# The order of the first copies in a projection stage, and of the fills and their waits at the start of an attention stage

**Profile.** One profiled execution on the slowest core, in us unless ns is written; L12 is line 12 of the kernel. 1 busy time (PEld: TensorE's weight loads), 2 busy tenths in 40 slices (PEclk: granted clock), 3 DMA queues, 4 the chain that ended last, 5 costly groups with the idle time before them and its releaser, 6 DMA issues. The chain is left out here.

```text
span 1790.0 us, 42283 instructions
## 1 busy us (share of the span) xinstructions
PE 1551.8 (87%) x13730; PEld 1008.8 (56%) x13730; DVE 1382.9 (77%) x2605; ACT 968.5 (54%) x2369; POOL 606.7 (34%) x416
## 2 busy tenths in 40 slices
PE   4499998998999999999973975899999999996376
PEld 3233333333333333333352874799999999996366
DVE  6799998998999899899654335588888888886522
ACT  4257886887887787788831325244444444442121
POOL 4600000000000000000015332788888888871624
PEclk9679999999999999999985996999999999997589
DMA  3321110011000110011063312011111222215340
GB/s 110 107 65 31 32 32 23 27 32 33 27 25 30 33 32 22 29 32 32 14 187 109 102 40 73 25 48 47 47 47 47 47 47 47 47 35 159 121 116 27
DMA packets 89477, 97.81 MB, mean 55 GB/s; under 512 B 12556, under 2 KB 74121, under 8 KB 89296
## 3 DMA queue, kind: packets, MB, share of 16 engines
q1 hardware_dynamic: 84176, 83.27, 16.5%
q0 software_dynamic: 5120, 12.26, 2.0%
HBM read 40.91 MB, written 31.85 MB: 41 GB/s over the span
## 5 line engine op out<-in xcount | busy, mean ns | idle before, releaser
L600 DVE TENSOR_REDUCE chunk_max<-ps_max 128x1 f32<-128x512 f32 (+3 forms) x1280 | 694.7, 603 | 65.9 <-PE ps_max L696 56.1
L647 ACT ACTIVATE probs<-ps_s 128x512 f32<-128x512 f32 (+3 forms) x1280 | 606.9, 533 | 177.4 <-PE ps_s L688 149.7
L1301 POOL TENSOR_TENSOR lane_products<-L,q 128x1024 f32<-128x1024 f32 x176 | 411.8, 2375 | 121.1 <-DMA L<-ident_rows 69.8
L669 PE MATMUL ps_s<-Qs,Ks 50*128 50x512 bf16 (+3 forms) x1280 | 377.2, 354 | 33.1 <-issue 14.2
L679 PE MATMUL ps_max<-Ks,Qs 48*128 48x512 bf16 (+3 forms) x1280 | 386.1, 361 | 13.8 <-POOL Vp L536 10.2
L742 PE MATMUL ps_o<-probs,Vp 128*32 128x512 f32 (+3 forms) x2560 | 344.1, 563 | 3.3 <-ACT probs L647 0.4
L669 PEld LDWEIGHTS ps_s<-Qs,Ks 50*128 50x128 bf16 x1280 | 113.9, 93 | 386.4 <-DVE chunk_max L600 326.8
L564 POOL COPY Vp<-V 128x128 f32 (+1 forms) x32 | 9.5, 300 | 740.8 <-PE ps_o L742 740.8
L1591 DVE TENSOR_TENSOR weighted<-exp_scores,psV_s 128x2048 f32<-128x2048 f32 x88 | 197.0, 2280 | 0.0
L1682 PE MATMUL psZT<-ident,weighted 128*128 128x128 f32 x1408 | 165.6, 273 | 1.8 <-DVE weighted L1591 1.8
L1682 PEld LDWEIGHTS psZT<-ident,weighted 128*128 128x128 f32 x1408 | 156.4, 140 | 2.0 <-DVE weighted L1591 2.0
(11 more groups left out here) (212 smaller groups left out, 2157.1 us busy)
## 6 DMA issues: line engine op xcount, KB each, us to landing
m_w<-in_L_ffn_w_dram SPq DMA_DIRECT2D x24, 512.0 KB, 7.0
dispatched<-blank SPq DMA_DIRECT2D x32, 258.0 KB, 3.0
m_d<-dispatched SPq DMA_DIRECT2D x14, 516.0 KB, 3.8
L<-q SPq DMA_DIRECT2D x16, 448.0 KB
Qs<-q_parts SPq DMA_DIRECT2D x192, 32.0 KB
Ks<-k_parts SPq DMA_DIRECT2D x192, 32.0 KB
L<-q SPq DMA_DIRECT2D x20, 192.0 KB
L<-q SPq DMA_DIRECT2D x28, 128.0 KB
```

Of the source, the lines that this page charges most:

```text
L600: nc.vector.tensor_reduce(out, scores[:, 0:w], axis=AX.X, op=ALU.max).then_inc(max_reduced, 1)
L647: nc.scalar.activation(dst, ps_s[(k + r) % R][:, q0:], ACT.Exp, scale=SCALE).then_inc(exp_done, 1)
L669: last = nc.tensor.matmul(ps_s[(k + r) % R][:, q0:], K[r][rows, kt * P:(kt + 1) * P], Q[r][rows, g * QW + q0:(g + 1) * QW], start=True, st ...
L1301: return nc.gpsimd.tensor_tensor(c.lane_products[ch % 2][:, l].rearrange("p (j m) d -> p j m d", m=LANES), c.L[ch][:, :, l * W_LANE:(l + 1 ...
```

**Starting point.**

| | before |
|---|---|
| time, median of 3 (lowest to highest) | 1790.92 us (1790.68 to 1791.46) |
| profiled execution, its own time | 1791.73 us |
| its span | 1790.0 us |
| TensorE busy over the span | 1551.8 us (87%) |
| VectorE, ScalarE, GpSimd busy | 1382.9, 968.5, 606.7 us |
| last work of `project` starts | 66.19 us |
| first work of `attend` starts | 70.43 us |
| first score matmul of `attend` starts | 76.31 us |
| granted TensorE clock, 76 to 108 us | 0.50 |
| granted TensorE clock, 112 to 144 us | 1.00 |

**Computes.**

```python
x = x + attention(layernorm(x))          # stages "project" and "attend"
x = x + ffn(layernorm(x))                # 16 experts, top 1, capacity 256
x = x + scan_layer(layernorm(x))
x = x + ffn(layernorm(x))

def attention(x):                        # 16 heads of 8 features, causal
    q, k, v = (x @ W.T + b for W, b in ((Wq, bq), (Wk, bk), (Wv, bv)))
    scores = where(k_pos > q_pos, -inf, q @ k.T / sqrt(8))
    return softmax(scores - max(scores)) @ v @ Wo.T + bo
```

**Modification.** ScalarE's loop over the chunks is written out; the copy of chunk 0 now stands between the two roots, and the wait for the biases behind the second root. In `attend` GpSimd fills `chunk_max` first, then `ones_row`, then `Vp` and `probs0`; VectorE starts behind three fills; the copy queue needs four for the rows of ones; TensorE's wait for all fills is moved to the first scores for the exponentials (head 0, step 0), so that its first scores for the maxima wait only for the loaded Q and K. ScalarE's wait for `FILLED` is as before.

```diff
-            for b in range(B):
+            def deviations(b):
                 half = slice(b * NB, (b + 1) * NB)
                 act.wait_ge(stat_steps, 4 * (b + 1))
                 nc.scalar.activation(std[:, half], var[:, half], ACT.Sqrt).then_inc(std_done, 1)
-            act.wait_ge(b_loaded, 64)
-            with act.Fori(0, NCH // 4) as it:
-                for k in range(4):
-                    ch, u = it * 4 + k, k % 2
-                    act.wait_ge(xT_in_psum, ch + 3)
-                    act.wait_ge(v_in_psum, ch + 1)
-                    nc.scalar.activation(xnT[u][:], psT[u][:], ACT.Copy).then_inc(xT_copied, 1)
-                    act.wait_ge(stored[k], it * 32 + 32)
...
+
+            deviations(0)
+            for ch in range(NCH):
+                k, u = ch % 4, ch % 2
+                act.wait_ge(xT_in_psum, ch + 3)
+                act.wait_ge(v_in_psum, ch + 1)
+                nc.scalar.activation(xnT[u][:], psT[u][:], ACT.Copy).then_inc(xT_copied, 1)
+                if ch == 0:
+                    deviations(1)
+                    act.wait_ge(b_loaded, 64)
+                act.wait_ge(stored[k], ch // 4 * 32 + 32)
...
@@ attend, copy queue
-            sp.wait_ge(made, FILLED)
+            sp.wait_ge(made, R + 1)
@@ attend, GpSimd
-            for t, value in [(t, 0.0) for t in Vp] + [(t, LEAST) for t in chunk_max] + [(probs0, 0.0), (ones_row, 1.0)]:
+            for t, value in [(t, LEAST) for t in chunk_max] + [(ones_row, 1.0)] + [(t, 0.0) for t in Vp] + [(probs0, 0.0)]:
@@ attend, VectorE
-            dve.wait_ge(made, MADE)
+            dve.wait_ge(made, R)
@@ attend, TensorE
-            pe.wait_ge(made, MADE)
-
...
                         if isinstance(s, int) and s == 0:
                             pe.wait_ge(ones_loaded, 32 * R)
+                            pe.wait_ge(made, MADE)
```

More of the change, by code:

```diff
@@ L260, in _ @@
                 nc.scalar.activation(std[:, half], var[:, half], ACT.Sqrt).then_inc(std_done, 1)
-            act.wait_ge(b_loaded, 64)
-            with act.Fori(0, NCH // 4) as it:
-                for k in range(4):
-                    ch, u = it * 4 + k, k % 2
-                    act.wait_ge(xT_in_psum, ch + 3)
-                    act.wait_ge(v_in_psum, ch + 1)
-                    nc.scalar.activation(xnT[u][:], psT[u][:], ACT.Copy).then_inc(xT_copied, 1)
-                    act.wait_ge(stored[k], it * 32 + 32)
[L269 to L275, removed]
+            deviations(0)
[8 more added lines that the diff above has]
+                act.wait_ge(stored[k], ch // 4 * 32 + 32)
+                act.wait_ge(rest_done, ch * 2 + 2)
+                for a in range(2):
+                    act.wait_ge(qk_in_psum, ch * 2 + a + 1)
+                    nc.scalar.activation(parts[k][:, a, 0, :], psQK[u][a][:], ACT.Identity, bias=bias_cols[:, a:a + 1])
+                    nc.scalar.activation(full[u][:, a, :], psQK[u][a][:], ACT.Identity, bias=bias_cols[:, a:a + 1])\
+                      .then_inc(full_done, 1)
         @block.tensor
```

**Effect.** Run time stayed within half a per cent, down by 0.22%.

The changed kernel takes 1783.70 us (median of 22 runs, 1777.40 to 1790.30). The kernel before takes 1787.01 us on the same occasions (22 runs, 1780.72 to 1793.10); its three runs that the prediction had are among them. The ratio is 0.9978, with a 95% interval of 0.9967 to 0.9988: 0.22% faster, or 3.9 us of 1787.01; the two medians lie 3.3 us apart. The profiled execution of the change took 1786.42 us with a span of 1784.7 us, 5.3 us under the span of before.

A forecast was written before the change was run, and what follows sets the result against it. Most of the kernel, mainly attention at TensorE and VectorE, was taken to keep its work. 1790.9 us less 3.3 for the first stage and 0.2 for attention gave 1787.4 us, range 1785.0 to 1790.0.

The forecast's parts named there:

- First stage: Copy of chunk 0 put first: VectorE's first split 2.9 us earlier; a shift of 3 to 4.5 us reaches the barrier.
- Attention: Start of attention: first score matmul waits for Q and K, little earlier; gain ends at the negated maxima, 0 to 0.3 us.
- the sum's first term: Time of the whole kernel before the change, 1790.9 us, from which the gains were subtracted.
- Faster: Whole kernel: the change makes it faster, chance 0.47.
- the same one: Whole kernel: the time stays the same, chance 0.46.
- slower: Whole kernel: the change makes it slower, chance 0.07.
- The way to the slower side: TensorE's lower clock covers more of the first head, or GpSimd and VectorE meet differently, costing over 3 us; some 1795 us.

The follow-up runs named there:

- the one without the addition: The changed kernel without GpSimd's 8.81 us addition of the output bias to X at the start of attention; 1781.38 us, ratio to before 0.9964.

**Why the prediction was right or wrong.**

**What made the kernel faster.** ScalarE had the copy of chunk 0 behind the root of the second half's variance, for which it stood idle 7.42 us, while TensorE's transposes of that chunk were finished at 16.95 us. With the copy first, it starts at 16.92 instead of 20.85 us, TensorE makes Q and K during the wait, and VectorE starts the first split 3.01 us earlier (24.99 to 21.98). The first-stage edit alone gave a ratio of 0.9975 (0.9954 to 0.9995), the full change 0.9978 (0.9967 to 0.9988). With the loop written out but the copy left behind both roots, VectorE's last split came 41.88 us behind the second root; with the copy moved as well it came at 38.96. That 2.9 us is the place of the copy, and the main cause. It is read from distances inside the stage of single executions: three kernels with the copy moved gave 38.95 to 39.11 us. The times alone don't separate the kernel with the loop merely written out, at a ratio of 0.9987 (0.9969 to 1.0004), from the full change.

**First stage, predicted 3 to 4.5 us, sized at 3.3: right.** The first split was forecast near 22.1 us and came at 21.98. Chunk 1 was forecast to gain up to 4.5 us, if its matmuls left their slow phase earlier, and gained 4.25. Of this 3.93 us are the shift of chunk 0's copy itself (20.85 to 16.92), and 0.32 came from its four transposes, 0.60 us instead of 0.92; its Q and K matmuls took 1.98 us in both kernels. The 0.32 us are no merit of the change: a kernel with the old first stage also had transposes of 0.60 us, and one with the new first stage 0.95. Not all of the 4.25 us reached the barrier: with its input early VectorE meets GpSimd's work sooner, and chunk 1's cast of a 128x512 tile, 0.43 us before with GpSimd idle, took 1.15 us beside it. At that chunk's second split the shift was 3.41 us, and from chunk 3 on 3.67 us. The prediction took the whole for the place of the copy. With the loop merely written out and the copy left in its place the distance from root to last split was 41.88 us, against 42.56 and 42.29 in two executions of the old first stage. These 0.4 to 0.7 us are a part that the prediction didn't name; the two executions of one program differ by 0.27 us, and in which matmul TensorE's faster rate sets in differs as well, so whether any of this is due to the loop is open.

**Attention, predicted 0 to 0.3 us, sized at 0.2: nothing came, which is inside the range.** The prediction had two reasons: Q and K land only when the fills end, and a cast that the addition holds swallows what is left. The first decided. TensorE's first score matmul started 5.90 us into the stage after the change and 5.88 before, because K lands when GpSimd's last fill ends. The second holds too: in the one execution in which K came 0.1 us sooner, the cast grew by 0.1 us. In five kernels that differ in the order of fills, the waits and the first stage, the score matmul behind the cast started 16.43 to 16.45 us into the stage; in the one without the addition the cast took 0.17 us instead of 2.69, and the matmul came at 13.94. That the addition holds the cast is now shown. The prediction had inferred it from two ends that it took to coincide at 85.5 us, and misread one: the addition ended at 85.54 us, the cast at 86.01 (83.32 and 2.69). The cast ends 0.47 us behind the addition and 0.03 us behind three small fills of GpSimd after it; whether these hold it too is open. The Trainium skill (SBUF — State Buffer, section "SBUF: two separate sides") says that VectorE and GpSimd contend for one pair of ports when the VectorE instruction runs in a two-port mode, or has two inputs in SBUF while GpSimd reads SBUF: the one that starts first holds the pair for its whole instruction, and the other is blocked. This case agrees as far as its rows go: the addition started 6.59 us ahead of the cast, which waited for it, while reductions of VectorE ran beside the addition as fast as without it (eight that read PSUM in 4.08 us in both kernels, the one from SBUF that forms the negated maxima 0.19 us in both). That the cast runs in such a mode is not shown.

**The time, 1787.4 us with a range of 1785.0 to 1790.0: wrong, measured 1783.7.** The step that failed is the sum's first term, 1790.9 us. It stood on three runs of the kernel before that lay within 0.8 us of one another. Over 22 runs this kernel took from 1780.72 to 1793.10 us, with a median of 1787.01; the 19 runs besides those three have a median of 1786.5, and only two of them lie above 1790. The term was thus 3.9 us too high, and that accounts for the whole miss of 3.7 us: as a difference 3.5 us were forecast, and 3.3 were measured between the medians, 3.9 by the ratio. The difference held; the level didn't, and the range of 5 us left no room for single runs that scatter over 12.4 us.

**Faster, given a chance of 0.47, the same one of 0.46.** The measured 0.22%, with an interval of 0.12 to 0.33%, lies wholly on the faster side. The prediction drew no line between the two, so the runs don't decide between these chances; slower, given 0.07, did not come.

**The way to the slower side,** some 1795 us, was that earlier work would bring TensorE's lower clock into more of the first head, or change how GpSimd and VectorE meet at a cost of over 3 us. Neither happened. The granted clock is 0.50, the lower level, up to about 109 us before and up to about 105 us after, so it rose with the work. GpSimd and VectorE did meet differently, but the stage kept 3.67 us of its gain.

**What to carry to other kernels.**

An engine's program is a queue: look for an instruction that is ready but stands behind one that waits for another engine, and move the ready one ahead; the worth is the distance to where the next engine's chain begins, not the idle time that vanishes (7.42 us of idle time held 2.9 us). Before a wait is loosened, look at what arrives next to it, here a load at the same instant, and at the first later point that is fixed by something else, here a GpSimd addition; a gain ahead of such a point can be waited away, as 0.1 us was here. Where single runs of a kernel scatter over 12.4 us, three that agree within 1 us say little of its level.

**What the runs showed of the hardware.**

The granted clock of the profile and the rate of the matmuls differ at the beginning of the program. Stretches of the kernel before (length, busy time of PE, PEld, DVE, ACT and POOL with its count, granted TensorE clock, DMA share, GB/s; 1.00 is the higher level, 0.50 the lower):

```profile
20.00:24.00 4.00, 2.42 (x3) 1.18 (x4) 0.75 (x5) 1.12 (x3) 0.04 (x1) 1.00 0.00 0
...
104.00:108.00 4.00, 4.00 (x28) 1.01 (x24) 2.40 (x5) 2.12 (x5) 0.30 (x1) 0.50 0.31 79
108.00:112.00 4.00, 3.93 (x36) 1.05 (x34) 3.12 (x10) 2.93 (x7) 0.00 (x0) 0.82 1.00 262
```

The same of the kernel after:

```profile
100.00:104.00 4.00, 4.00 (x28) 1.21 (x26) 2.23 (x5) 1.93 (x6) 0.30 (x1) 0.50 0.24 70
104.00:108.00 4.00, 3.93 (x38) 1.01 (x34) 3.54 (x10) 3.34 (x8) 0.00 (x0) 0.90 0.98 215
```

Between 20 and 24 us the column says 1.00, the higher level (2.4 GHz), yet the Q and K matmuls of chunk 0 take 3.78 us for four, and those of chunk 1, in the same shape, 1.98. At the start of this program the rate is to be read from the matmuls. The later stretches show the rise in the first head: 0.82 between 108 and 112 us before, 0.90 between 104 and 108 us after. Counted from the stage's first work the rise came 39.0 us in before, 38.1 after, and 37.6 with the attention edit alone as well as with the loop merely written out; the first `inv` came 68.74, 68.36, 68.24 and 68.25 us in. (The moments of the rise are estimates from the granted clock of stretches of 1 us: 0.79 from 109 to 110 us before, 0.59 from 104 to 105 after, 0.61 and 0.87 from 107 to 108 in the other two.) The 0.4 us by which `inv` came earlier than the first stage explains thus goes with the point of the rise, which differs between these executions as much without the change as with it.

When the faster rate sets in also differs between executions of the same first-stage program: chunk 0's V matmuls began at the same moment in the kernel before and in the one with the attention edit alone, and took 1.92 us in one and 1.40 in the other; the four transposes of chunk 1 behind them took 0.92 and 0.60. The first two lines are of the kernel before, the others of the attention edit alone:

```profile
25.15 1.92 PE L308 MATMUL psV<-W_T,xnT 128*128 128x128 f32 x8
...
26.86 0.92 PE L299 MATMUL psT<-ident,xn 128*128 128x128 f32 x4
...
25.14 1.40 PE L308 MATMUL psV<-W_T,xnT 128*128 128x128 f32 x8
...
26.38 0.60 PE L299 MATMUL psT<-ident,xn 128*128 128x128 f32 x4
```

The last split of the stage came 0.28 us sooner with it (62.88 against 63.16 us). The Trainium skill (TensorE: Matmul & The Clock Gate, section "What's actually happening") says that the number of matmuls at the lower rate varies between runs of one kernel; these two traces, of one first-stage program, agree.

The time that the unchanged parts take scatters by about as much as the change is worth. The kernels with the first-stage edit alone, with the attention edit alone and with the loop merely written out reached the expert stage's first statistics at 912.9 to 913.0 us, all 1.6 to 1.7 us ahead of before (914.6), though one of them had gained 2.4 us by the start of attention and another 0.3. The kernel with the first-stage edit alone was level with before again at that stage's first `m_d` product, at 982.3 us in both. What in these parts takes or gives such times was not looked into.
